# Windowed attention with a gate: row products between scores and weightings, row maxima ahead of VectorE's other work

### What does this kernel compute?

```python
q = (xn @ Wq + bq)                      # 32 heads of 64
k, v = (xn @ Wk + bk), (xn @ Wv + bv)   # 8 heads of 64, each for 4 query heads
q, k = rope(q) * SCALE, rope(k) * SCALE
scores = where(abs(i - j) <= 128, q @ k.T, -1e9)
attn = softmax(concat([scores, sink]))[..., :-1]
s = concat_heads(attn @ v) @ Wo + bo
# x_q is xn / scale, rounded to float8; scale = max(abs(xn)) / 448 over all batches
g = silu(x_q @ W_ffn.T + b_ffn)
out = x + s * g
```

### What does the change do?

- TensorE: `row(0)` now stands between the first and the second block of scores; in a quarter whose bank `ring[1]` nobody else uses, `row(1)` follows the second block, and the heads go in the order 0, 1, 2, 3; in the others (0, 2, 1, 3) `row(3)` comes after `weighed(3)`. `heads_at` picks the order by the quarter of the step, where `heads_of` picked it by the tile.
- VectorE: three or four maxima stand ahead of `beside`; `other` chunks still come after the first maximum.
- GpSimd: `first_low` comes ahead of `turn_rest`; in quarter 2 of `k = 6` `keys_sum` comes ahead of both, and in quarter 3 `keys_low` comes behind `cut` and `second_low`.
- TensorE's wait for all weights at the third query projection becomes a wait for the projection weights; the gate's and output's weights are waited for in `ffn` and `out_project`.

```diff
+def heads_at(it, q):
+    return (0, 2, 1, 3) if q == 0 or chunk_at(it // KV, it % KV, q) is not None else (0, 1, 2, 3)
...
@@ gpsimd step
-                    if (k, q) == (6, 3) and new_keys:
-                        keys_low(quad)
                     if real(it):
                         cut(it, q)
...
-                    if q == 2 and real(a):
-                        turn_rest(a)
-                        first_low(a)
                     if (k, q) in ((2, 0), (6, 2)) and new_keys:
                         keys_sum(quad)
                     if (k, q) == (2, 0) and new_keys:
                         keys_low(quad)
+                    if q == 2 and real(a):
+                        first_low(a)
+                        turn_rest(a)
                     if q == 3 and real(a):
                         second_low(a)
+                    if (k, q) == (6, 3) and new_keys:
+                        keys_low(quad)
@@ vector step
+                    order = heads_at(it, q)
                     if real(r):
-                        maximum(r, tile, 0)
+                        maximum(r, tile, 0, order)
...
+                    if real(r):
+                        maximum(r, tile, order[1], order)
+                        maximum(r, tile, order[2], order)
+                        if order[1] == 1:
+                            maximum(r, tile, 3, order)
                     beside(it, n, k, q)
-                    for h in heads_of(tile)[1:]:
-                        if real(r):
-                            maximum(r, tile, h)
                     if real(back(it, q, 2)[0]):
                         o_low(*back(it, q, 2))
+                    if real(r) and order[1] == 2:
+                        maximum(r, tile, 3, order)
                     if real(back(it, q, 1)[0]):
                         normalised(*back(it, q, 1))
@@ tensor ffn, queries, out_project
+                if n == 0:
+                    pe.wait_ge(s_w_lo_done, FFN_CHUNK + 1)
...
                     if a == 2:
-                        pe.wait_ge(s_w_lo_done, N_CHUNKS)
+                        pe.wait_ge(s_w_lo_done, W_CHUNKS)
...
+                if c == 0 and q == 0:
+                    pe.wait_ge(s_w_lo_done, N_CHUNKS)
@@ tensor score_rows
-                if h < 2:
-                    upto(pe, s_max_done, done - (0 if h == 1 else 1 if q == 0 else 2))
+                if h == 0:
+                    upto(pe, s_max_done, done - GROUP + heads_at(*back(it, slot, 1)).index(2) + 1)
+                elif h == 1:
+                    upto(pe, s_max_done, done)
                 else:
-                    pe.wait_ge(s_max_done, done + heads_of(q).index(h - 2) + 1)
+                    pe.wait_ge(s_max_done, done + order.index(h - 2) + 1)
@@ tensor step
                     if q == 0 and real(it + 2):
                         queries(it + 2, 0)
                     if real(it):
                         scores(it, q, 0)
+                    row(0)
+                    if real(it):
                         scores(it, q, 1)
                     if q == 0 and real(it + 2):
                         queries(it + 2, 1)
...
-                    if q == 0:
-                        weighed(0)
-                        extra()
-                        row(0)
-                        weighed(1)
-                        row(1)
-                        weighed(2)
-                        row(2)
-                    else:
-                        row(0)
-                        maxima_turn()
-                        extra()
-                        if it == -1 and q == 3:
-                            largest()
-                        weighed(0)
-                        third block of scores
-                        row(2)
-                        weighed(1)
-                        row(1)
-                        weighed(2)
-                    heads_turn()
-                    row(3)
-                    weighed(3)
+                    maxima_turn()
+                    if heads_at(it, q)[1] == 2:
+                        extra()
+                        weighed(0)
+                        third()
+                        row(2)
+                        weighed(1)
+                        row(1)
+                        if it == -1 and q == 3:
+                            largest()
+                        weighed(2)
+                        heads_turn()
+                        weighed(3)
+                        row(3)
+                    else:
+                        row(1)
+                        extra()
+                        weighed(0)
+                        third()
+                        row(2)
+                        weighed(1)
+                        row(3)
+                        weighed(2)
+                        heads_turn()
+                        weighed(3)
```

More of the change, by code:

```diff
@@ L117, in window @@
     return k0, (min(q + 1, TILES - 1) - k0 + 1) * P
-def heads_of(q):
-    return (0, 1, 2, 3) if q == TILES - 1 else (0, 2, 1, 3)
 def chunk_at(n, k, q):
@@ L851, in values, with maximum @@
                                         ALU.add).then_inc(s_v_done, 1)
-            def maximum(b, q, h):
-                dve.wait_ge(s_max_pe, TILES * GROUP * b + GROUP * q + heads_of(q).index(h) + 1)
+            def maximum(b, q, h, order):
+                dve.wait_ge(s_max_pe, TILES * GROUP * b + GROUP * q + order.index(h) + 1)
                 if q % 2 == 0 and h == 0:
@@ L1064, in turn_max, with score_rows @@
                 last.then_inc(s_max_turned_pe, 1)
-            def score_rows(b, q, h, it, slot):
+            def score_rows(b, q, h, it, slot, order):
                 if q == 0 and h == 0:
@@ L1193, in row @@
                         if real(r):
-                            score_rows(r, tile, h, it, q)
+                            score_rows(r, tile, h, it, q, heads_at(it, q))
                     def weighed(h):
@@ L1222, in heads_turn @@
                             turn_o(*c2)
[L1224 to L1230, removed]
                     def extra():
@@ L1245, in extra, with third @@
                             ffn(n, q // 2)
-                    if q == 0:
-                        weighed(0)
-                        extra()
-                        row(0)
-                        weighed(1)
-                        row(1)
-                        weighed(2)
-                        row(2)
-                    else:
-                        row(0)
-                        maxima_turn()
-                        extra()
-                        if it == -1 and q == 3:
-                            largest()
-                        weighed(0)
+                    def third():
                         if real(it) and len(BLOCKS[q]) > 2:
                             scores(it, q, 2)
+                    if q == 0 and real(it + 2):
+                        queries(it + 2, 0)
+                    if real(it):
+                        scores(it, q, 0)
+                    row(0)
+                    if real(it):
+                        scores(it, q, 1)
+                    if q == 0 and real(it + 2):
+                        queries(it + 2, 1)
+                    maxima_turn()
[3 more added lines that the diff above has]
+                        third()
                         row(2)
```

### What does the profiler show before the change?

The page is one execution under the profiler, slowest core; times in us unless marked ns, Lnnn a source line. Parts: engine busy times, 40 slices in busy tenths (PEclk is TensorE's granted clock), DMA queues, the critical chain, the costliest instruction groups (busy, mean ns, idle before and its releaser), DMA issues.

```text
span 1923.3 us, 33899 instructions
## 1 busy us (share of the span) xinstructions
PE 1735.8 (90%) x11139; PEld 1513.9 (79%) x11139; DVE 1151.5 (60%) x3643; ACT 980.5 (51%) x2405; POOL 1022.7 (53%) x1019
## 2 busy tenths in 40 slices
PE   2379998999989998999989999899998999899998
PEld 1268887888878887788878888788887888788887
DVE  7646665566656665556655666556664666555664
ACT  2234553455544564455644555455554556545554
POOL 3436545465546555456555654646554655555551
PEclk8578998999999998999999999999998999999999
DMA  4532442534343443334443344253434344334440
GB/s 170 115 64 61 94 75 50 100 64 88 64 83 72 94 83 58 78 75 85 79 74 69 78 94 75 50 103 64 89 61 72 80 94 83 57 73 80 83 83 23
DMA packets 79678, 150.88 MB, mean 78 GB/s; under 512 B 12688, under 2 KB 28816, under 8 KB 75408
## 3 DMA queue, kind: packets, MB, share of 16 engines
q1 hardware_dynamic: 79504, 148.71, 39.5%
HBM read 18.64 MB, written 4.19 MB: 12 GB/s over the span
## 4 chain that ended last, share of the span: by engine, by line
PE 76%; DVE 11%; issue 7%; ACT 1%; DMA 1%; POOL 0%; SPq 0%; DVEq 0%; POOLq 0%
PE pv_bank L1123 21%; PE ring L1084 12%; PE ring L1031 12%; PE acc L1146 10%; PE score L1107 8%; PE score L1109 7%; DVE junk L862 5%; PE ring L1040 2%; PE ring L1133 2%; PE ring L1021 1%; PE ring L1062 1%; ACT stage L608 1%; DVE x_in L773 0%; DVE x_in L739 0%; DVE row_max L862 0%
## 5 line engine op out<-in xcount | busy, mean ns | idle before, releaser
L862 DVE CUSTOM_DVE_ANT_0 junk<-ring,mask,sink 128x384 bf16<-128x384 f32 (+1 forms) x1024 | 548.6, 544 | 651.3 <-PE ring L1084 643.7
L1123 PEld LDWEIGHTS pv_bank<-v,stage 128*128 128x128 f32 x5120 | 710.6, 196 | 20.2 <-issue 5.0
L1123 PE MATMUL pv_bank<-v,stage 128*128 128x65 f32 x5120 | 707.7, 270 | 0.9 <-DVE o_norm L877 0.8
L529 POOL TENSOR_SCALAR_AFFINE_SELECT stage<-stage 128x512 f32<-128x512 f32 x384 | 244.6, 652 | 626.4 <-ACT stage L608 626.1
L608 ACT ACTIVATE stage<-score 128x512 f32<-128x512 f32 x640 | 353.8, 593 | 294.2 <-PE score L1109 293.9
L1084 PE MATMUL ring<-kT_high,qT_full 128*128 128x384 f32 (+1 forms) x1024 | 392.5, 384 | 96.9 <-DVE row_max L862 74.9
L1084 PEld LDWEIGHTS ring<-kT_high,qT_full 128*128 128x128 f32 x1024 | 199.2, 195 | 184.7 <-DVE row_max L862 149.6
L1107 PE MATMUL score<-qT_full,kT_high 128*128 128x512 f32 x640 | 270.8, 423 | 0.0
L1109 PE MATMUL score<-qT_high,kT_low 68*128 68x512 f32 x640 | 259.9, 406 | 0.0
L662 ACT ACTIVATE oT_hi<-ring 128x256 fp32r<-128x256 f32 x256 | 97.0, 379 | 220.6 <-PE ring L1133 220.4
L641 ACT ACTIVATE qT_high<-ring,ident 4x256 fp32r<-4x256 f32 x512 | 196.4, 452 | 4.1 <-PE ring L1062 0.9
(11 more groups left out here) (114 smaller groups left out, 2623.8 us busy)
## 6 DMA issues: line engine op xcount, KB each, us to landing
qT_high<-qT_full SPq DMA_DIRECT2D x64, 512.0 KB, 4.5
qT_full<-q_first SPq DMA_DIRECT2D x64, 256.0 KB, 4.2
qT_full<-q_first_hi SPq DMA_DIRECT2D x64, 256.0 KB, 5.3
qT_full<-q_second SPq DMA_DIRECT2D x64, 256.0 KB, 4.2
qT_full<-q_second_hi SPq DMA_DIRECT2D x64, 256.0 KB, 5.3
kT_high<-k_first_hi SPq DMA_DIRECT2D x128, 64.0 KB, 3.0
kT_high<-k_second_hi SPq DMA_DIRECT2D x128, 64.0 KB, 2.8
x_res<-in_x SPq DMA_DIRECT2D x11, 512.0 KB, 6.0
```

The lines of the kernel that those rows point to most:

```text
L529: nc.gpsimd.affine_select(out=pr, in_=pr, compare_op=ALU.is_ge, fill=0.0, base=0, pattern=[[0, GROUP], [sign, P]], channel_multiplier=-sign) \
L862: nc.vector.tensor_tensor_reduce(junk[:, h % 2, 0:cols], ring[h % 2][:, 0:cols], mask[:, m0:m0 + cols], 1.0, sink[:, col:col + 1], ALU.add ...
L1123: last = nc.tensor.matmul(pv[:, h, :], prob[:, q % 2 * 3 + n, h * P:(h + 1) * P], v[:, slot, k, :], start=(n == 0), stop=(n == len(BLOCKS[ ...
```

### How long did it take before?

| what | value |
|---|---|
| timed runs, median (lowest to highest) | 1929.8 us (1925.65 to 1934.31) |
| profiled execution, its own time | 1925.06 us |
| its span | 1923.3 us |
| TensorE busy | 1735.8 us (90%) |
| VectorE busy | 1151.5 us (60%) |
| GpSimd busy | 1022.7 us (53%) |
| ScalarE busy | 980.5 us (51%) |
| granted TensorE clock, whole span | 0.948 |

### What did the forecast say?

The prediction took TensorE, busy for 90% of the span, as the bound. It summed 28 + 20 + 35 + 5 - 25 = 63 us, from 1930 to about 1867 us, and predicted 1865 us, range 1832 to 1903.

### Did it help?

Faster: a run takes 7.7% less time than it did.

| what | before | after |
|---|---|---|
| timed runs, median (lowest to highest) | 1932.05 us (1925.65 to 1934.31) | 1784.32 us (1775.93 to 1788.93) |
| profiled execution, its span | 1923.3 us | 1774.2 us |
| TensorE busy | 1735.8 us (90%) | 1635.2 us (92%) |
| granted TensorE clock, whole span | 0.948 | 0.975 |

The ratio is 0.9235, 95% interval 0.9193 to 0.9278: 147.7 us less, where 63 were forecast. (The kernel before was timed once more beside it.)

A forecast was written before the change was run, and what follows sets the result against it.

The forecast's parts named there:

- nearly all its steady idle time is in three waits: TensorE's steady state: busy for 90% of the span, so the forecast sums only changes to these waits.
- GpSimd's key sums first: Before the maxima's product, once per batch: key sums some 3.9 us earlier remove nearly all of 27.7 us.
- VectorE's maxima ahead of its other work: At the row products: 72 waits for maxima, 52.9 us, lose two thirds, 35 us, and perhaps 5 us of clock.
- 25 us of new waits: Head transposes, two quarters per batch: gate's bias addition behind three maxima lengthens each wait from 0.8 to about 2 us.
- The clock term: Slow matmuls after waits: 3 us back per maxima's product wait, 20 us in all, and perhaps 5 us with row maxima.
- The start stays bound by VectorE: Kernel start: VectorE's work there is unchanged, so it still sets the bound; no gain counted.
- the moved wait for weights: At the query projections: brings little, as ScalarE still waits for all weights before the same projections.
- The way to the other side: Normalisation held back: new 2 us waits plus 3 us clock in about 20 quarters, about 1950 us; slower given 0.06.

### Why was the prediction wrong: the right waits, with one of them priced at less than half of its size?

The forecast was 1865 us (1832 to 1903) and the time is 1784 us. The direction and the named waits were right. The sum came to 63 us (28 for GpSimd's order, 20 of clock behind those waits, 35 for the waits for maxima, 5 of clock, less 25 of new waits), and 148 were measured.

- **"TensorE is busy for 90% of the span, and nearly all its steady idle time is in three waits": this step failed.** It took busy time as work that no reordering can shorten, and so priced TensorE's wait for row maxima by its idle time, 52.9 us, of which 35 should go. All those waits stood at one place: in nearly each quarter the last of four row products came right behind two transposes and needed a PSUM bank whose maximum VectorE was still taking, or had not yet begun behind its other work. Over seven batches TensorE stood there for some 91 us (0.51 us from the second transpose to the row product in 226 quarters, where the changed kernel takes 0.11 us from there to its next product). The matmul rows show 57.8 us of it as idle time; the transposes' modelled ends cover the other 33 us, 0.15 us a quarter, so that they were called busy. The weight load rows of the same group hint at it: 184.7 us of idle time against the matmul's 96.9. After the change this wait is gone. Of the 139 us that seven batches gained, at least 49 were neither idle time nor clock, and these 33 are the part whose place is known; that of the other 16 stays open.
- **The main cause of the measured gain is that this last row product no longer waits for a maximum that VectorE has not finished.** With it alone moved behind the last weighting, the kernel before took 1861.0 us, 75.1 us less, half of the 147.7 us. Moved by just two matmuls, it still gave 67.7 us. Put back alone in the changed kernel, it cost 75.3 us. VectorE's order alone gave 29.6 us (put back alone in the changed kernel, it cost 32.7) and GpSimd's alone 40.0; the three add up to 144.7 us of the 147.7. What the other moved row products and the weights' waits are worth was not run by itself, but the changed kernel with the last row product put back was 73.4 us faster than before, where the orders of VectorE and GpSimd alone add up to 69.6, and with VectorE's order put back 119.1 us faster, where the row product and GpSimd's order alone add up to 115.1. If the parts add, some 4 us are left for them, less than the runs can tell from nothing. That they add is partly chance: the row product's move and VectorE's order take from the same wait, and the clock came back only with all together.
- **GpSimd's key sums first: the waits right, what they are worth alone too high.** The forecast was that seven waits of 4 us before the maxima's product go, with the slow matmuls behind them, 48 us. They went, and the part alone gave 40.0 us, of which the profiled execution shows 27: some 7 at the start and 21 in seven batches. In the batches idle time fell by 12 us and not by 28, since the row products then waited longer for maxima, and the time at the lower clock by 20 us, worth at most 10 where 20 were forecast.
- **VectorE's maxima ahead of its other work, 35 us and 5 of clock, against 25 us of new waits: near in idle time, partly by luck.** In the changed kernel no row product waits for a maximum from 180 to 1680 us; the projections wait 11 us for one instead, so some 41 us went of 52.9. The transposes wait 16.8 us for the gate's bias where it was 5.4, the weightings 10.4 us for the normalisation, the row products 8.8 us for the keys' transfer. So the wait that was forecast to grow by 25 us grew by 11, and the others were not forecast. In all, idle time in seven batches fell by 41 us where 38 were forecast (28 + 35 - 25).
- **The clock term was mis-sized: 25 us forecast, up to 49 measured.** The clock of the whole span rose from 0.948 to 0.975. In seven batches the time at the lower level, 1.2 GHz, fell from 109.2 to 10.2 us. The forecast counted it mainly behind the seven 4 us waits, but the kernel before had 17 stretches at that level between 200 and 1800 us, only seven of them at the end of these waits, and no one part of the change removed them. GpSimd's order alone left 88.7 us at that level, VectorE's alone 92.2, the row product alone 61.4; and undoing VectorE's order or the row product in the changed kernel brought back 95.6 and 88.7 us. The page "TensorE: Matmul & The Clock Gate" of the Trainium skill (Terms) prices throttled time at the part of the clock pulses that is lost; by that, 99 us less at half clock are 49.5 us, an estimate. No run here shows the clock's share apart from that of the waits.
- **"The start stays bound by VectorE", and the moved wait for weights brings little: nearly right.** The first gate product came 6.4 us earlier (135.2 against 141.6 us); with GpSimd's order alone it came at 134.9 us.
- **The way to the other side**, that the other work would hold back the normalisation in about 20 quarters: that wait did arise, 26 times in 1500 us, but for 10.4 us in all. The 1950 us given for it don't follow from its terms: 20 times 2 + 3 us and the 25 us beside them, against 28 + 20 us, give about 2007 us.

In the trace a transpose pair that starts at 903.96 us and lasts 0.39 us covers a stop of TensorE until 904.38, which the weight load's row puts at 0.27 us. The page "Perfetto Trace Analysis" of the Trainium skill (Summary: the profiler window per engine type) calls the end of a TensorE instruction an estimate, and its section Identifying the Most-Contended Engine says that the matmuls' busy share is no good measure of how close a kernel is to roofline. The traces agree that it tells little of what can still be gained: that share rose only from 90% to 92% while the time fell by 7.6%.

### What carries over to other kernels?

Read a TensorE wait on the weight load's row as well as on the matmul's: where the first idles much longer (184.7 against 96.9 us here), short waits may recur under the ends of the matmuls before them, and a busy share of 90% is no floor. The difference of the two rows is no measure of the wait, as a weight load also idles when nothing is held up; the steps from start to start are one (0.51 us against 0.11 here). Then look for an instruction that needs what another engine has only just begun, and put a few hundred ns of independent work between them; two matmuls were enough here for 67.7 of 75.1 us, though 38.4 us of longer waits stayed. Where the clock falls behind idle time, price the reorderings together, since each alone left 61 to 92 of 109 us at the lower level and all of them together 10.

### What did the runs show of the hardware?

- Little idle time went with much time at the lower clock. Between the changed kernel and the one with the last row product put back, idle time in seven batches rose only from 56.3 to 71.7 us, but the time at the lower level rose from 10.2 to 88.7 us. No wait of the latter from 200 to 1650 us was longer than 1.8 us.
- A 128x384 row product costs TensorE less before a product of scores than before a weighting: in the changed kernel, at the full clock, the median from its start to the next matmul's is 178 ns before scores and 260 ns before a weighting. This had no part in the 75.1 us of the last row product moved alone: there it stands before an output product, and the median is 259 ns.
